# Batches of the last layer sorted by fours of one expert, and the order worked out by GpSimd

## The chip, the cores and the metric

One Trainium2 chip, one core of it. The engines named here are TensorE (matmuls, PE in the profile), ScalarE (ACT), VectorE (DVE), GpSimd (POOL) and SyncE (SP, which only issues DMAs here). The metric is the device time of one execution in microseconds (us), the median of the runs.

## What is computed

x has 32 batches of 128 tokens with 128 features. Four layers are added to it one after the other (h is the x that the layer sees):

```python
# L0: 8 experts and a shared one, all for every batch, weighed by gates of the batch
x = x + (1 - sg) * sum_e g[b, e] * (silu(h @ Wg[e]) * (h @ Wu[e])) @ Wd[e] \
      + sg * (silu(h @ Sg) * (h @ Su)) @ Sd
# L1: gelu(h @ fc1), then 96 shared columns and 32 of expert itok_B_0_15[b]
# L2: x + h @ W[itok_B_0_63[b]] + bias
# L3: the batch's own expert, type_label = itok_B_0_2[b], and a shared one
hg = gelu(h @ Wi0[type_label]); hl = h @ Wi1[type_label]
expert_out = (hg * hl) @ Wo[type_label]
share_out = gelu(h @ sWi0) * (h @ sWi1) @ sWo
weights = softmax(relu(concat(expert_out[:, 0], share_out[:, 0]) @ g0) @ g1)
x = x + expert_out * w0 + share_out * w1
```

The inputs draw itok_B_0_2 from 0, 1 and 2; the weights have five experts.

## The kernel before

x lies in SBUF turned, 128 features on the partitions, 32 x 128 tokens along them. Work goes in groups of four batches (GB = 4, 512 columns; NG = 8 groups, LAST = 7). Float32 precision is had from three matmuls (`three`): every operand is split into a high part (ScalarE, a Copy to fp32r) and a low part (VectorE, value minus high part, `split_lo`, L678), and high x high, low x high and high x low are summed in PSUM.

*Layer 0* runs in rounds: round 0 for the shared expert, rounds 1 to 8 for the eight others. A round has 32 tiles, t = 0 to 31: eight groups by four chunks of 128 hidden features. In a tile TensorE makes gate (psG) and up (psU) of tile s and the down product (psY) of tile s - 4. ScalarE makes silu of psG and the high part of `hid` of the tile before. VectorE multiplies, adds a piece of psY to x, and makes the low part. psG and psU have two banks each, so gate of tile s waits for silu of tile s - 2. SyncE loads a round's weights into `raw` (load_set); the copy that a round uses is split a third at a time in the round before (split_third, third_lo). A later layer's work is done on the side: the weights of the last layer are loaded in four parts into `stage` (load_parts, 1 MB each; `stage` is another name for ebuf), split into h1 by ScalarE (part_high, L507) and VectorE (part_low), and written to w3_split in HBM (store_parts). The first part_high stands in ScalarE's program at tile 13 of round 1, between two evictions.

*Order of the batches.* Before the last layer the batches are sorted so that two neighbours have one expert, as far as they go in pairs; the fourteen pairs of groups 0 to 6 share an expert each, and the four batches of group 7 are taken singly. The order is worked out in round 0 by VectorE in 24 small instructions between its tiles (sort_step), on 32 partitions. Between them SyncE carries a column out to HBM and back as a row, twice, and the result at last (to_rows, order_out). `perm` holds batch and expert by place.

*Last layer.* GpSimd copies the four batches of a group out of x into xg in sorted order (gather), when x3_done says that enough batches have left layer 2. A slot of TensorE (l3_slot) alternates for eight tiles k: expert_in(g, half, i) on even k, shared_in on odd k, with the down products behind them. For the experts one matmul has 256 columns, as two batches share the weights. load_pair(q) brings an expert's six thirds (high and low, 1.5 MB) from w3_split into one of four slots of rbuf. scale, gates and mixing follow in VectorE, GpSimd and ScalarE; SyncE stores the results (store_group) between the loads. Group 7 is done in a form of its own (last_group).

SyncE's queue at the start, after the loads of x, weights and indices: load_parts(0), to_rows twice, order_out, load_set(0, 2, 3), load_set(1, 3, 6), and then set by set. GpSimd's: two iotas, seven copies of fc2's weights into w2 (L412), eight copies of L1's expert columns (L420), then x's first group split (L428, L430), more columns, gather (L444), scale (L456).

Of the kernel before, what the change touches and what calls it, by code (L numbers as in the profile page):

```python
# [18 lines left out]
F32 = mybir.dt.float32  # L19
F32R = mybir.dt.float32r  # L20
I32 = mybir.dt.int32
# [3 lines left out]
P = 128  # L25
B = 32
# [27 lines left out]
GIN = 7  # L54
# [3 lines left out]
PAIRS = 2 * LAST  # L58
# [12 lines left out]
def build_kernel(nc, xt, fside, sgate, idx, wsets, fc1_t, fc1_b, fc2_t, ex_t, tab1, W2, b2,  # L71
                 w3, g0, g1, out):
    with ExitStack() as ctx:
# [42 lines left out]
        col_id = sb("col_id", [B, B], I32)  # L116
        col_f = sb("col_f", [B, B])
        odd_f = sb("odd_f", [B, B // 2])
        left_f = sb("left_f", [B, B])
        e_i = sb("e_i", [B, 1], I32)  # L120
        e_f = sb("e_f", [B, 1])
        same = sb("same", [B, B])
        earlier = sb("earlier", [B, B])
        later = sb("later", [B, B])
        rank_of = sb("rank_of", [B, 8])
        key_row = sb("key_row", [B, B])
        pos_row = sb("pos_row", [B, B])
        at_pos = sb("at_pos", [B, 3, B])
        found = sb("found", [B, 2])
        found_i = sb("found_i", [B, 2], I32)  # L130
# [20 lines left out]
        stage = ebuf[:, :, :].rearrange("p a f -> p (a f)")  # L151
        esb = h1f[:, 2 * F:6 * F].rearrange("p (a j n) -> p a j n", a=2 * 2, j=GB)
# [77 lines left out]
        ids_ok, sort_ok, hop = sem("ids_ok"), sem("sort_ok"), sem("hop")  # L230
        perm_in, xg_done = sem("perm_in"), sem("xg_done")
# [13 lines left out]
        perm_f = nc.dram_tensor("perm_f", (2, B), F32, kind="Internal").ap()  # L245
        perm_i = nc.dram_tensor("perm_i", (2, B), I32, kind="Internal").ap()
# [5 lines left out]
        def _(sp):  # L252
# [43 lines left out]
            def to_rows(row, sorted_by, col, wanted):  # L296

                sp.wait_ge(sort_ok, wanted)
                with nc.allow_non_contiguous_dma(reason="32 numbers"):
                    sp.dma_start(perm_f[row:row + 1, :].rearrange("o b -> b o"), col).then_inc(hop, 16)  # L300
                sp.wait_ge(hop, 16 * (2 * row + 1))
                sp.dma_start(sorted_by[:, :], perm_f[row:row + 1, :].rearrange("o b -> (o b)").partition_broadcast(B)) \
                    .then_inc(hop, 16)

            def order_out():

                sp.wait_ge(sort_ok, 3)
                with nc.allow_non_contiguous_dma(reason="64 numbers"):
                    sp.dma_start(perm_i.rearrange("a b -> b a"), found_i[:, :]).then_inc(hop, 16)
                sp.wait_ge(hop, 16 * 5)  # L310
                sp.dma_start(perm[0:1, :, :], perm_i.rearrange("(o a) b -> o a b", o=1)).then_inc(perm_in, 16)
                sp.wait_ge(perm_in, 16)
# [30 lines left out]
            def load_pair(q):  # L343

                g, pr = q // 2, q % 2
                n = sp.value_load(perm[0:1, 1, 2 * q:2 * q + 1], min_val=0, max_val=E3 - 1)
                if g >= 2:
                    sp.wait_ge(e_done, 4 * (g - 2) + 2 * (pr + 1))
                elif q == 0:
                    sp.wait_ge(d_done, TL0)  # L350
                at = (1 + q % SLOTS) * 2 * WSET
                sp.dma_start(rbuf[:, at:at + 2 * WSET].bitcast(F32),
                             w3_split.rearrange("p (v f) -> p v f", v=THIRDS)[:, bass.ds(n * 3, 3), :]
                             .rearrange("p v f -> p (v f)")).then_inc(pair_in[q % SLOTS], 16)

            def load_single(j):
                n = sp.value_load(perm[0:1, 1, 2 * PAIRS + j:2 * PAIRS + j + 1], min_val=0, max_val=E3 - 1)
# [15 lines left out]
            load_pair(0)  # L373
            load_pair(1)
            load_cats(2)
            load_cats(3)
            load_pair(2)
            load_cats(4)
            load_pair(3)
# [26 lines left out]
        def _(pool):  # L406
            pool.iota(row_id[:, :], pattern=[[0, 1]], base=0, channel_multiplier=1).then_inc(hot_ok, 1)
            pool.iota(col_id[:, :], pattern=[[1, B]], base=0, channel_multiplier=0).then_inc(ids_ok, 1)
# [4 lines left out]
            pool.wait_ge(idx_in, 16)  # L413
# [22 lines left out]
            def gather(g):  # L436

                pool.wait_ge(x3_done, min(4 * (g + 2), B))
# [19 lines left out]
            pool.wait_ge(perm_in, 16)  # L458
# [217 lines left out]
        def _(ve):  # L676
# [76 lines left out]
            def step(n):  # L753
                ve.wait_ge(ids_ok, n)

            def sort_step(t):

                batch = row_f[0:B, 0:1]
                if t == 9:
                    one_hot()  # L760
                if t == 11:
                    step(1)
                    ve.tensor_copy(col_f[:, :], col_id[:, :]).then_inc(ids_ok, 1)
                    ve.tensor_copy(e_f[:, :], e_i[:, :]).then_inc(ids_ok, 1)
                if t == 12:
                    step(3)
                    ve.tensor_scalar(same[:, :], idxf[0:B, 2, :], e_f[:, 0:1], None, ALU.is_equal).then_inc(ids_ok, 1)
                    ve.tensor_scalar(odd_f[:, :], col_f[:, 0:B // 2], 2.0, 1.0, ALU.mult, ALU.add).then_inc(ids_ok, 1)
                if t == 14:
                    ve.tensor_scalar(left_f[:, :], col_f[:, :], -1.0, 2.0 * B, ALU.mult, ALU.add).then_inc(ids_ok, 1)  # L770
                    step(6)
                    ve.scalar_tensor_tensor(out=earlier[:, :], in0=col_f[:, :], scalar=batch, in1=same[:, :],
                                            op0=ALU.is_lt, op1=ALU.mult).then_inc(ids_ok, 1)
                if t == 15:
                    ve.scalar_tensor_tensor(out=later[:, :], in0=col_f[:, :], scalar=batch, in1=same[:, :],
                                            op0=ALU.is_gt, op1=ALU.mult).then_inc(ids_ok, 1)
                    step(8)
                    ve.tensor_reduce(rank_of[:, 2:3], earlier[:, :], mybir.AxisListType.X, ALU.add).then_inc(ids_ok, 1)
                if t == 17:
                    ve.tensor_tensor(later[:, :], later[:, :], left_f[:, :], ALU.mult).then_inc(ids_ok, 1)  # L780
                    step(10)
                    ve.tensor_scalar(earlier[:, 0:B // 2], odd_f[:, :], rank_of[:, 2:3], None, ALU.is_equal) \
                        .then_inc(ids_ok, 1)
                if t == 20:
                    ve.tensor_reduce(rank_of[:, 3:4], later[:, :], mybir.AxisListType.X, ALU.max).then_inc(ids_ok, 1)
                    step(12)
                    ve.tensor_reduce(rank_of[:, 4:5], earlier[:, 0:B // 2], mybir.AxisListType.X, ALU.add) \
                        .then_inc(ids_ok, 1)
                if t == 21:
                    ve.tensor_scalar(rank_of[:, 5:6], rank_of[:, 3:4], -2.0, 4.0 * B, ALU.mult, ALU.add).then_inc(ids_ok, 1)  # L790
                    ve.tensor_scalar(rank_of[:, 6:7], batch, 2.0, 1.0, ALU.mult, ALU.add).then_inc(ids_ok, 1)
                if t == 22:
                    step(15)
                    ve.scalar_tensor_tensor(out=rank_of[:, 5:6], in0=batch, scalar=1.0 / (2 * B), in1=rank_of[:, 5:6],
                                            op0=ALU.mult, op1=ALU.add).then_inc(ids_ok, 1)
                    step(16)
                    ve.tensor_tensor(rank_of[:, 6:7], rank_of[:, 6:7], rank_of[:, 5:6], ALU.subtract).then_inc(ids_ok, 1)
                if t == 23:
                    step(17)
                    ve.scalar_tensor_tensor(out=rank_of[:, 0:1], in0=rank_of[:, 6:7], scalar=rank_of[:, 4:5],  # L800
                                            in1=rank_of[:, 5:6], op0=ALU.mult, op1=ALU.add).then_inc(sort_ok, 1)
# [375 lines left out]
        def _(pe):  # L1177
# [126 lines left out]
            def expert_in(g, half, i):  # L1304

                slot_, cols = 2 * half + i // 2, slice(i // 2 * 2 * P, (i // 2 + 1) * 2 * P)
                if i % 2 == 0:
                    pe.wait_ge(pair_in[slot_], 8 * g + (16 - 8 * half))
# [231 lines left out]
```

## Time and profile before

| | |
|---|---|
| median of 3 runs | 802.85 us (802.8 to 804.12) |
| profiled execution, its own time | 804.64 us |
| its span, first to last instruction | 802.5 us |
| TensorE busy | 795.3 us, 99% |
| VectorE busy | 610.3 us, 76% |
| ScalarE busy | 466.2 us, 58% |
| GpSimd busy | 54.7 us, 7% |
| mean granted TensorE clock | 1.000 |

Busy time is the union of an engine's instructions in the profile; matmuls are pipelined and their ends are modelled, so the spacing of their starts says more than their durations. The span leaves out what lies before the first and after the last instruction of the program.

### The profile page before, as it was taken

What the parts mean: (1) busy time and instruction counts of PE and PEld (TensorE: products, weight loads), DVE (VectorE), ACT (ScalarE), POOL (GpSimd) and SP (SyncE); (2) the same over time, 40 slices, a digit from 0 to 9 for tenths busy, and PEclk for the clock granted to TensorE, in tenths of its full rate; (3) what the DMA queues carried; (4) which work ended last, traced back from release to release, by engine and by line L of the source; (5) the groups of instructions that cost most, each with busy time, mean ns of one, the idle gap of its engine ahead of it and who ended that gap; (6) DMA issues with size and microseconds to landing.
All of it is one profiled execution on the core that took longest, in us unless ns stands there. A gap on an engine that the chain in (4) does not pass through costs nothing.

```text
span 802.5 us, 14107 instructions
## 1 busy us (share of the span) xinstructions
PE 795.3 (99%) x3990; PEld 677.2 (84%) x3990; DVE 610.3 (76%) x1260; ACT 466.2 (58%) x837; POOL 54.7 (7%) x112
## 2 busy tenths in 40 slices
PE   9999999999999999999999999999999999999997
PEld 7888888888888888888888888888889999999996
DVE  6988787788788788778778878878873356677776
ACT  6665665555566556556555656555674356666653
POOL 0300000000000000000000000001001130071500
PEclk9999999999999999999999999999999999999999
DMA  8000201003200000500100230000213645517301
GB/s 300 29 1 2 79 1 41 0 1 102 96 1 16 24 0 0 198 0 0 40 0 0 98 127 1 0 1 0 92 37 151 207 170 170 219 60 288 105 1 54
DMA packets 18101, 54.43 MB, mean 68 GB/s; under 512 B 3236, under 2 KB 12020, under 8 KB 15092
## 3 DMA queue, kind: packets, MB, share of 16 engines
q1 hardware_dynamic: 17604, 53.38, 18.8%
q14 instruction: 50, 0.41, 0.2%
q10 hardware_dynamic: 432, 0.39, 0.2%
q8 instruction: 15, 0.25, 0.1%
HBM read 43.28 MB, written 10.49 MB: 67 GB/s over the span
## 4 chain that ended last, share of the span: by engine, by line
PE 98%; DVE 1%; DMA 0%; ACT 0%; issue 0%; DVEq 0%; ACTq 0%
PE psG L1180 10%; PE psG L1181 10%; PE psG L1182 10%; PE psU L1180 10%; PE psU L1181 10%; PE psU L1182 10%; PE psY L1180 10%; PE psY L1181 10%; PE psY L1182 10%; PE psY L1254 4%; PE psX L1263 1%; PE psG L1325 0%; PE psU L1325 0%; DMA xT<-in_xt 0%; PE psY L1363 0%; DVE hid L1108 0%
## 5 line engine op out<-in xcount | busy, mean ns | idle before, releaser
L487 ACT ACTIVATE act<-psG 128x512 f32<-128x512 f32 x288 | 172.2, 598 | 237.3 <-PE psG L1182 230.8
L725 DVE TENSOR_TENSOR hid<-act,psU 128x512 f32<-128x512 f32 x288 | 197.5, 686 | 110.6 <-ACT act L487 104.3
L678 DVE TENSOR_TENSOR rbuf<-hid,rbuf 128x512 fp32r<-128x512 f32 x288 | 196.9, 684 | 0.0
L493 ACT ACTIVATE rbuf<-hid 128x512 fp32r<-128x512 f32 x288 | 179.5, 623 | 1.7 <-DVE hid L725 1.5
L1180 PE MATMUL psG<-xhi,rbuf 128*128 128x512 f32 (+1 forms) x379 | 142.3, 375 | 0.0
L1181 PE MATMUL psG<-xhi,rbuf 128*128 128x512 f32 (+1 forms) x379 | 141.1, 372 | 0.0
L1180 PE MATMUL psU<-xhi,rbuf 128*128 128x512 f32 (+1 forms) x379 | 141.0, 372 | 0.0
L1181 PE MATMUL psU<-xhi,rbuf 128*128 128x512 f32 (+1 forms) x379 | 141.0, 372 | 0.0
L1182 PE MATMUL psG<-xlo,rbuf 128*128 128x512 f32 (+1 forms) x379 | 140.9, 372 | 0.0
L1182 PE MATMUL psU<-xlo,rbuf 128*128 128x512 f32 (+1 forms) x379 | 140.9, 372 | 0.0
L1180 PE MATMUL psY<-rbuf 128*128 128x512 f32 x288 | 112.1, 389 | 0.0
L1181 PE MATMUL psY<-rbuf 128*128 128x512 f32 x288 | 112.0, 389 | 0.0
L1182 PE MATMUL psY<-rbuf 128*128 128x512 f32 x288 | 112.0, 389 | 0.0
L706 DVE SCALAR_TENSOR_TENSOR xT<-psY,gates,xT 128x128 f32<-128x128 f32 x288 | 98.7, 344 | 2.2 <-PE psY L1182 2.2
L1180 PEld LDWEIGHTS psU<-xhi,rbuf 128*128 128x128 f32 x379 | 71.5, 189 | 12.6
L1182 PEld LDWEIGHTS psU<-xlo,rbuf 128*128 128x128 f32 x379 | 71.6, 189 | 12.5
L1180 PEld LDWEIGHTS psG<-xhi,rbuf 128*128 128x128 f32 x379 | 71.7, 189 | 12.3
L1181 PEld LDWEIGHTS psU<-xhi,rbuf 128*128 128x128 f32 x379 | 71.5, 189 | 12.4
L1182 PEld LDWEIGHTS psG<-xlo,rbuf 128*128 128x128 f32 x379 | 71.4, 188 | 12.4
L1181 PEld LDWEIGHTS psG<-xhi,rbuf 128*128 128x128 f32 x379 | 71.6, 189 | 12.2
L1180 PEld LDWEIGHTS psY<-rbuf 128*128 128x128 f32 x288 | 54.1, 188 | 11.5 <-DVE xT L706 0.2
L1182 PEld LDWEIGHTS psY<-rbuf 128*128 128x128 f32 x288 | 54.1, 188 | 11.2
(160 smaller groups left out, 772.0 us busy)
## 6 DMA issues: line engine op xcount, KB each, us to landing
rbuf<-w_split SPq DMA_DIRECT2D x14, 1536.0 KB, 6.3
w_split<-h SPq DMA_DIRECT2D x4, 2048.0 KB, 10.0
raw<-in_wsets SPq DMA_DIRECT2D x9, 768.0 KB, 5.3
ebuf<-in_w SPq DMA_DIRECT2D x4, 1024.0 KB, 5.4
wcat<-in_W SPq DMA_DIRECT2D x32, 64.0 KB, 2.1
out_x<-h SPq DMA_DIRECT2D x30, 64.0 KB, 1.6
xT<-in_xt SPq DMA_DIRECT2D x7, 256.0 KB, 6.0
raw<-in_w SPq DMA_DIRECT2D x2, 768.0 KB, 5.3
```

The lines of the kernel that those rows point to most:

```text
L487: sc.activation(act[:, c % 2, :], psG[c % 2][:, :], ACT.Silu).then_inc(silu_done, 1)
L493: sc.activation(ring((s - 1) // FC % 2, k, 0), hid[:, k, :], ACT.Copy).then_inc(hi_done, 1)
L678: ve.tensor_tensor(dst, value, hi.bitcast(F32), ALU.subtract).then_inc(done, 1)
L706: ve.scalar_tensor_tensor(out=xb, in0=psY[s // FC % 2][:, c * P:(c + 1) * P], scalar=gates[:, bass.ds(T - 8, 1)], in1=xb, op0=ALU.mult, op ...
L725: ve.tensor_tensor(hid[:, c, :], act[:, c % 2, :], psU[c % 2][:, :], ALU.mult).then_inc(mul_done, 1)
L1180: pe.matmul(bank_, whi, mhi, start=start, stop=False)
L1181: pe.matmul(bank_, wlo, mhi, start=False, stop=False)
L1182: return pe.matmul(bank_, whi, mlo, start=False, stop=stop)
L1254: mm = pe.matmul(psY[half][:, c * P:(c + 1) * P], w2[:, half, c, i, :], h1[:, half, i, c * P:(c + 1) * P], start=i == 0, stop=i == FC - 1)
L1263: mm = pe.matmul(psX[half][:, j * P:(j + 1) * P], wcat[:, half, j, :], xT[:, bass.ds(g * GT + j * P, P)], start=True, stop=True)
```

## The change

The batches are sorted so that groups 0 to 4 hold four batches of one expert each (QUADS = 5); groups 5 and 6 hold two pairs each, group 7 four batches taken singly. In groups 0 to 4 a product of the expert is one matmul of 512 columns in place of two of 256. Nine weight loads take the place of fourteen (LOADS); a slot of rbuf is freed by the whole group. The slots of the last layer are written out one by one in TensorE's program instead of a loop over pairs.

The order is worked out by GpSimd alone, at the head of its queue, on partition 0, in squares of 32 x 32 numbers that lie along the partition. These lie in `stage`, some rows in xg. Sums along a row are made by halving (sum_along). VectorE's sort_step and SyncE's trips through HBM are gone, and one small load (e_i). SyncE now issues load_set(0, 2, 3) first, waits for the order, then issues load_parts(0) and load_set(1, 3, 6). gather(g) waits for more batches.

```diff
-GIN = 7
+GIN = 6
-PAIRS = 2 * LAST
+QUADS = 5
+LOADS = QUADS + 2 * (LAST - QUADS)
...
+        square = [stage[0:1, n * B * B:(n + 1) * B * B] for n in range(3)]
+        rows = xg[0:1, 5 * GT:6 * GT].rearrange("p (n b) -> p n b", b=B)
...
-                sp.dma_start(e_i[:, :], idx[2:3, :].rearrange("o b -> b o")).then_inc(g_in, 16)
...
+            load_set(0, 2, 3)
+            sp.wait_ge(perm_ok, 2)
             load_parts(0)
-            to_rows(0, key_row, rank_of[:, 0:1], 1)
-            to_rows(1, pos_row, rank_of[:, 1:2], 2)
-            order_out()
-            load_set(0, 2, 3)
             load_set(1, 3, 6)
...
+            def load_expert(q):
+
+                g, at = (q, GB * q) if q < QUADS else (QUADS + (q - QUADS) // 2, 2 * q + 2 * QUADS)
+                n = sp.value_load(perm[0:1, 1, at:at + 1], min_val=0, max_val=E3 - 1)
+                if q >= SLOTS:
+
+                    sp.wait_ge(e_done, 4 * (q - SLOTS) + 4)
+                elif q == 0:
+                    sp.wait_ge(d_done, TL0)
...
-            for g in range(2, LAST):
-                load_pair(2 * g)
-                if g in (4, 6):
-                    store_group(g - 4, g - 3)
-                load_pair(2 * g + 1)
-                if g in (4, 6):
-                    store_group(g - 3, g - 2)
+            for q in range(SLOTS, LOADS):
+                load_expert(q)
+                if q in (5, 6, 7, 8):
+                    store_group(q - 5, q - 4)
...
+            def sum_along(into, n, width, done):
+
+                grid_, w, i = grid(n, width), width // 2, 0
+                while w >= 1:
+                    pool.wait_ge(sort_ok, done + i)
+                    pool.tensor_tensor(grid_[:, :, 0:w] if w > 1 else into.unsqueeze(2), grid_[:, :, 0:w],
+                                       grid_[:, :, w:2 * w], ALU.add).then_inc(sort_ok, 1)
+                    w, i = w // 2, i + 1
...
+                pool.iota(id_row[:, :], pattern=[[1, B]], base=0, channel_multiplier=0).then_inc(step, 1)
+                pool.iota(square[0].bitcast(I32).rearrange("p (a b) -> p a b", a=B), pattern=[[1, B], [-1, B]],
+                          base=0, channel_multiplier=0).then_inc(step, 1)
+                pool.wait_ge(idx_in, 16)
+                pool.tensor_copy(expert, idxs[0:1, 2, :]).then_inc(step, 1)
...
+                pool.wait_ge(step, 5)
+                pool.tensor_tensor(grid(0), down_rows(expert), along(expert), ALU.subtract).then_inc(step, 1)
+                pool.tensor_scalar(grid(1), grid(2), 0.0, None, ALU.is_gt).then_inc(step, 1)
...
+                pool.wait_ge(step, 11)
+                pool.tensor_tensor(grid(1), grid(1), grid(0), ALU.mult).then_inc(step, 1)
+                sum_along(rank, 1, B, 12)
...
+                pool.tensor_tensor(grid(1), grid(1), along(left), ALU.mult).then_inc(step, 1)
+                pool.tensor_tensor(grid(2), grid(2), along(left), ALU.mult).then_inc(step, 1)
+                sum_along(quad_key, 1, B, 38)
+                sum_along(pair_key, 2, B, 43)
...
+                sum_along(found_b, 0, B, 68)
+                sum_along(found_e, 2, B, 73)
+                pool.wait_ge(step, 78)
+                pool.tensor_copy(perm[0:1, 0, :], found_b).then_inc(perm_ok, 1)
+                pool.tensor_copy(perm[0:1, 1, :], found_e).then_inc(perm_ok, 1)
+
+            order_of_batches()
 
             pool.wait_ge(l1w_in, 48)
...
-                pool.wait_ge(x3_done, min(4 * (g + 2), B))
+                pool.wait_ge(x3_done, min(4 * (g + 4), B) if g < QUADS else B)
...
-                        sort_step(t)
+                        if t == 9:
+                            one_hot()
...
+                if g < QUADS:
+                    if i == 0:
+                        pe.wait_ge(pair_in[g % SLOTS], 16 * (g // SLOTS + 1))
+                    for bank_, q, free, done in ((psG, 0, gelu3, g3), (psU, 1, mul3, u3)):
+                        reach(pe, free, 8 * g + (2 * i - 1))
+                        three(bank_[0][:, :], pair_w(g % SLOTS, q, 0, i), pair_w(g % SLOTS, q, 1, i),
+                              xs(half, 0), xs(half, 1), True, True).then_inc(done, 1)
+                    return
...
-            l3_slot(1, 1)
-            with pe.Fori(1, NPAIR - 1) as p:
-                for half in range(2):
-                    l3_slot(2 * p + half, half, p - 1)
-            l3_slot(NG - 2, 0, NPAIR - 2)
+            for g in range(1, LAST):
+                l3_slot(g, g % 2, g // 2 - 1 if g >= 2 else None)
```

In all the new order has 80 instructions: 7 iotas and copies (2 of 1024 elements, 5 of 32), 17 tensor_scalar (6 of 1024, one of 256, one of 512, 9 of 32) and 56 tensor_tensor (12 of 1024, one of 256, one of 512, 5 of 32 outside the sums; six sums over rows of 32 with 512, 256, 128, 64 and 32 elements in their five steps; one over rows of 8 and one over rows of 16). Nearly each waits for the result of the step before.

## Rows read from the trace of the kernel before

**Rows 1.** The page: busy time of the engines, and shares of the ending chain.
```profile
PE 795.3 (99%) x3990; PEld 677.2 (84%) x3990; DVE 610.3 (76%) x1260; ACT 466.2 (58%) x837; POOL 54.7 (7%) x112
...
PE 98%; DVE 1%; DMA 0%; ACT 0%; issue 0%; DVEq 0%; ACTq 0%
```
**Rows 2.** Timeline of TensorE, round 1 (start us, duration us, engine, line, operation).
```profile
99.74 0.39 PE L1180 MATMUL psG<-xhi,rbuf 128*128 128x512 f32 x1
...
101.78 0.39 PE L1180 MATMUL psG<-xhi,rbuf 128*128 128x512 f32 x1
...
103.82 0.39 PE L1180 MATMUL psG<-xhi,rbuf 128*128 128x512 f32 x1
```
**Rows 3.** Timeline of TensorE, last layer: 17 of 256, then nine of 512.
```profile
699.86 0.28 PE L1181 MATMUL psG<-xhi,rbuf 128*128 128x256 f32 x1
...
701.89 0.40 PE L1180 MATMUL psG<-xhi,rbuf 128*128 128x512 f32 x1
...
703.28 0.39 PE L1180 MATMUL psY<-xhi,rbuf 128*128 128x512 f32 x1
...
703.96 0.28 PE L1180 MATMUL psG<-xhi,rbuf 128*128 128x256 f32 x1
```
**Rows 4.** Windows, VectorE's instructions of L678 alone, from 21 to 101 us.
```profile
21.00:101.00 80.00, 33.10 (x49) 1.00 0.07 23
```
**Rows 5.** Timeline of SyncE's queue.
```profile
14.52 0.34 SPq L283 DMA_DIRECT2D idxs<-in_idx  x1
14.90 0.34 SPq L286 DMA_DIRECT2D ebuf<-in_w  x1
...
79.53 0.22 SPq L311 DMA_DIRECT2D perm<-perm_i  x1
```
**Rows 6.** DMA issues with time to landing: the page, and those into ebuf.
```profile
g0s<-in_g SPq DMA_DIRECT2D x1, 128.0 KB, 6.8
...
DMA to landing us min/median/max: 5.2/5.6/7.9
```
**Rows 7.** GpSimd's instructions by line (duration ns min/median/max, first and last start us).
```profile
L412 POOL COPY w<-w x7: 504/507/967, 19.6 to 23.6; 128x384 f32<-128x384 f32 x7
...
L420 POOL COPY w<-xg x32: 290/296/754, 24.0 to 640.7; 128x128 f32 x32
...
L430 POOL TENSOR_TENSOR xlo<-xT,xhi x1: 1297/1297/1297, 554.3 to 554.3; 128x512 fp32r<-128x512 f32 x1
...
L456 POOL TENSOR_SCALAR h<-h,gw x16: 601/700/1397, 708.5 to 752.4; 128x128 f32<-128x128 f32 x16
```
**Rows 8.** Timeline of GpSimd and VectorE near 554 us.
```profile
553.24 1.01 POOL L428 CAST xhi<-xT 128x512 fp32r<-128x512 f32 x1 [526.33 <-DVE xT L706]
...
554.33 1.30 POOL L430 TENSOR_TENSOR xlo<-xT,xhi 128x512 fp32r<-128x512 f32 x1
...
555.11 1.07 DVE L678 TENSOR_TENSOR rbuf<-hid,rbuf 128x512 fp32r<-128x512 f32 x1
```
**Rows 9.** Timeline of ScalarE near the first part_high (L507).
```profile
99.60 0.63 ACT L507 ACTIVATE h<-ebuf 128x512 fp32r<-128x512 f32 x1
100.62 0.60 ACT L487 ACTIVATE act<-psG 128x512 f32<-128x512 f32 x1 [0.40 <-PE psG L1182]
```
**Rows 10.** The last layer: a gather, SyncE's last weight load, gate matmuls of slots 4 and 6.
```profile
666.39 0.96 POOL L444 COPY xg<-xT 128x128 f32 x2 [8.09 <-DVE xT L870]
...
753.15 0.36 SPq L352 DMA_DIRECT2D rbuf<-w_split  x1
...
734.11 0.34 PE psX L1379 x4
...
768.76 0.34 PE psX L1379 x4
```
**Rows 11.** Timeline of TensorE near the start.
```profile
7.78 0.63 PE L1180 MATMUL psG<-xhi,rbuf 128*128 128x512 f32 x1
...
10.34 0.40 PE L1180 MATMUL psG<-xhi,rbuf 128*128 128x512 f32 x1
```

More of the change, by code:

```diff
@@ L115, in build_kernel @@
         row_f = sb("row_f", [E2, 1])
[L116 to L130, printed above, removed]
+        id_row = sb("id_row", [1, B], I32)
         perm = sb("perm", [1, 2, B], I32)
@@ L229, in build_kernel @@
         part_in, part_hi, part_lo, part_out = sem("part_in"), sem("part_hi"), sem("part_lo"), sem("part_out")
-        ids_ok, sort_ok, hop = sem("ids_ok"), sem("sort_ok"), sem("hop")
-        perm_in, xg_done = sem("perm_in"), sem("xg_done")
+        sort_ok, perm_ok, xg_done = sem("sort_ok"), sem("perm_ok"), sem("xg_done")
         pair_in = [sem(f"pair_in{i}") for i in range(SLOTS)]
@@ L371, in store_group @@
                     store(g, j)
-            load_pair(0)
-            load_pair(1)
+            load_expert(0)
+            load_expert(1)
             load_cats(2)
             load_cats(3)
-            load_pair(2)
+            load_expert(2)
             load_cats(4)
-            load_pair(3)
+            load_expert(3)
             load_cats(5)
@@ L407, in _, with row, down_rows, along @@
             pool.iota(row_id[:, :], pattern=[[0, 1]], base=0, channel_multiplier=1).then_inc(hot_ok, 1)
-            pool.iota(col_id[:, :], pattern=[[1, B]], base=0, channel_multiplier=0).then_inc(ids_ok, 1)
+            def row(n):
+                return rows[0:1, n, :]
+            def down_rows(ap, width=B):
+                return ap.unsqueeze(2).to_broadcast([1, B, width])
+            def along(ap, width=B):
+                return ap.unsqueeze(1).to_broadcast([1, B, width])
+            def grid(n, width=B):
+                return square[n][:, 0:B * width].rearrange("p (a b) -> p a b", a=B)
@@ L456, in scale @@
                             pool.tensor_scalar(v, v, gw[:, w, n:n + 1], None, ALU.mult).then_inc(scaled, 1)
-            pool.wait_ge(perm_in, 16)
+            pool.wait_ge(perm_ok, 2)
             pool.wait_ge(w2_ready, B)
@@ L751, in one_hot @@
                 ve.tensor_scalar(hot[:, :, :], idxf[:, 0:2, :], row_f[:, 0:1], None, ALU.is_equal).then_inc(hot_ok, 1)
[L753 to L801, printed above, removed]
-                if t == 27:
-                    ve.wait_ge(sort_ok, 1)
-                    ve.wait_ge(hop, 32)
-                    ve.tensor_scalar(same[:, :], key_row[:, :], rank_of[:, 0:1], None, ALU.is_lt).then_inc(ids_ok, 1)
-                    step(18)
-                    ve.tensor_reduce(rank_of[:, 1:2], same[:, :], mybir.AxisListType.X, ALU.add).then_inc(sort_ok, 1)
-                if t == 30:
-                    ve.wait_ge(hop, 64)
-                    ve.tensor_scalar(at_pos[:, 2, :], pos_row[:, :], row_f[0:B, 0:1], None, ALU.is_equal) \
-                        .then_inc(ids_ok, 1)
-                    step(19)
-                    ve.tensor_tensor(at_pos[:, 0, :], at_pos[:, 2, :], col_f[:, :], ALU.mult).then_inc(ids_ok, 1)
-                if t == 31:
-                    ve.tensor_tensor(at_pos[:, 1, :], at_pos[:, 2, :], idxf[0:B, 2, :], ALU.mult).then_inc(ids_ok, 1)
-                    step(21)
-                    ve.tensor_reduce(found[:, :], at_pos[:, 0:2, :], mybir.AxisListType.X, ALU.add).then_inc(ids_ok, 1)
-                    step(22)
-                    ve.tensor_copy(found_i[:, :], found[:, :]).then_inc(sort_ok, 1)
@@ L1312, in expert_in @@
                         c = 2 * (i % 2) + n
-                        mm = three(bank_[0][:, n * 2 * P:(n + 1) * 2 * P], pair_w(slot_, q, 0, c), pair_w(slot_, q, 1, c),
-                                   xs(half, 0)[:, cols], xs(half, 1)[:, cols], True, True)
+                        mm = three(bank_[0][:, n * 2 * P:(n + 1) * 2 * P], pair_w(load % SLOTS, q, 0, c),
+                                   pair_w(load % SLOTS, q, 1, c), xs(half, 0)[:, cols], xs(half, 1)[:, cols], True, True)
                     mm.then_inc(done, 1)
@@ L1348, in expert_down @@
                     reach(pe, e_out, g)
+                if g < QUADS:
+                    three(psY[1][:, :], pair_w(g % SLOTS, 2, 0, i), pair_w(g % SLOTS, 2, 1, i),
+                          ehid(i, 0), ehid(i, 1), i == 0, i == FC - 1).then_inc(e_done, 1)
+                    return
+                load, cols = first_load(g) + i // 2, slice(i // 2 * 2 * P, (i // 2 + 1) * 2 * P)
                 for n in range(2):
                     c = 2 * (i % 2) + n
-                    mm = three(psY[1][:, cols], pair_w(slot_, 2, 0, c), pair_w(slot_, 2, 1, c),
+                    mm = three(psY[1][:, cols], pair_w(load % SLOTS, 2, 0, c), pair_w(load % SLOTS, 2, 1, c),
                                ehid(i, 0)[:, n * 2 * P:(n + 1) * 2 * P], ehid(i, 1)[:, n * 2 * P:(n + 1) * 2 * P],
```

95 lines of the change are left out of this document (67 added, 28 removed).

## Prediction, on record before the result

> **What bounds the kernel now.** I read the page first. TensorE is busy nearly the whole span and makes up almost all of the chain that ended last [rows 1]. Then the timeline of TensorE: in the first layer one tile of nine matmuls of 512 columns starts every 2.04 us (99.74, 101.78, 103.82), so 0.227 us a matmul, with no gap [rows 2]. The reader is to see that nothing but TensorE's own stream sets the time up to the last 15 us: a change gains only if it shortens that stream, and loses if it makes it wait. So I price what TensorE saves, and then look for the work that must now be ready earlier or is ready later.
>
> **What TensorE saves.** In the last layer an expert's product runs in pairs: two matmuls of 256 columns where five groups now get one of 512. Seventeen matmuls of 256 columns lie between 699.86 and 701.89, 0.1194 us each; nine of 512 between 701.89 and 703.96, 0.230 us each [rows 3]. A replaced pair costs 0.2388 us and its successor 0.230, or at best the 0.227 of the first layer [rows 2]. A group has 4 chunks x 3 products x 3 passes = 36 such pairs, so 180 in five groups: 180 x 0.0088 = 1.6 us. From below I take the first six of the nine, 701.89 to 703.28, 0.232 each: 1.2 us; from above 0.227: 2.1 us. The columns stay the same; only a remainder of each short matmul is saved. Five weight loads to SBUF fewer (9 instead of 14) hide behind the computing as before. The written-out loop I price at nothing: the chain holds TensorE for 98% of the span with loop and all [rows 1].
>
> **What VectorE loses.** Its small sort instructions in the first round go. They bought TensorE no time before, since the stream stood at 2.04 us a tile: 0 us.
>
> **What GpSimd gets.** By the diff 80 instructions on one partition: 56 tensor_tensor with 19,872 elements in all (12 of 1024 elements, the rest halving sums and small rows), 17 tensor_scalar with 7,200 (6 of 1024), and 7 iotas and copies with 2,208. One copy of 384 elements took at least 504 ns and one of 128 took 290 [rows 7]: 0.84 ns an element and 183 ns fixed. The tensor_tensor of 512 took 1297 [rows 7]: (1297 - 183) / 512 = 2.18 ns an element. The partition count differs (128 there, 1 here); an instruction's elements lie along the partition, so I keep the price. A tensor_scalar with a constant isn't in the trace. Bounds: the copy's 0.84 below; above, the tensor_scalar by a column, 601 ns for 128 [rows 7], 3.27 an element. I take 2.18: one input should cost no more than two, and the row of the same name is dearer than a copy. The sum:
> two inputs 19,872 x 2.18 = 43.3 us; tensor_scalar 7,200 x 2.18 = 15.7 (6.0 to 23.5); iotas and copies 1.9; fixed 80 x 0.183 = 14.6; about 59 waits for its own earlier result at 0.08 (the cast at 553.24 ended at 554.25, the tensor_tensor behind it began at 554.33 [rows 8]) = 4.7. Together 80 us, bounds 70.5 and 88.
> The Trainium skill says of the same price, in "GPSIMD Engine Reference", section 4.1, that one-input work on GpSimd runs at roughly line rate. By it the sum would be 70.5 instead of 80 us, and the end of the order some 10 us earlier; the column form at 601 ns for 128 elements against a copy's 290 speaks against it, the constant form no row shows.
>
> **The lock.** VectorE's subtraction of two SBUF tensors and a GpSimd instruction don't run together. The tensor_tensor of GpSimd stood from 554.33 to 555.63; the subtraction of VectorE that began at 555.11 took 1.07 us where others take 0.68, and a copy of 128 on GpSimd goes from 290 up to 754 [rows 7, 8]. Between 21 and 101 us VectorE makes 49 such subtractions (33.1 us busy, 0.68 each [rows 4], spaced at 0.61 when queued). Each holds GpSimd up by 0.61 us when it has work that reads, less when it is in its fixed part or waits for itself: 0.45 to 0.61, so 22 to 30 us in these 80; I take 26.
>
> **When the order is there.** The indices' DMA is issued at 14.52 [rows 5]; a neighbour lands after 6.8 us [rows 6], so the work starts at about 21. By 101 it has had 80 us, of which 54 are its own; 26 of 80 remain. What then happens to the cover decides (next part): VectorE stands by then, so the rest runs unhindered, and the order is ready at 127 us (bounds: 70.5 and 22 give 113.5; 88 and 30 give 139). Before, it was in place from the DMA of 79.53 on [rows 5].
>
> **Who waits for it.** Four things are moved behind it. (1) SyncE: load_parts(0), issued at 14.90 before [rows 5], now stands behind the wait for perm_ok, because the sort's squares lie in `stage`. (2) Behind that in SyncE's queue is load_set(1, 3, 6), needed at tile 9 of round 2, which is 136.5 + 18.4 = 155 us by the tile spacing: at 127 it is in time. Set 2 goes out earlier than before. (3) On GpSimd's queue the 15 copies into w2 are behind it; the layer that reads them starts near 600 us. (4) gather() now waits for 4 (g + 4) batches: group 4 for all 32, which is at 666.4 [rows 10]; four copies later (2.7 us) it is done, groups 5 and 6 by 674.5, long before ScalarE splits them. In the last layer SyncE's last weight load stands behind the stores as before (753.15 [rows 10]); it lands some 6 us later, and its user is tile 4 of slot 6, about two tiles ahead of the gate at 768.76 (slots are (768.76 - 734.11) / 2 = 17.3 us long [rows 10]), so 764: covered by 4 us.
> So (1) is what counts. ScalarE reads `stage` in part_high at tile 13 of round 1, at 99.60 [rows 9], between two evictions. It is in order: while it waits, the silu of tile 46 (100.62 [rows 9]) waits too. TensorE needs that silu for the gate matmul of tile 48 at 103.82 [rows 2]. Silu 0.60 and part_high 0.63 ahead of it [rows 9] put the last harmless landing at 102.6. A load of this size lands 5.6 us after issue (5.2 to 7.9 [rows 6]), so the order has to be ready by 97.0. What it is late goes onto TensorE's stream one for one: 127 + 5.6 - 102.6 = 30 us. Bounds: 113.5 gives 16.5, 139 gives 42.
>
> **After the wait.** Early in the run TensorE's matmuls of 512 columns stand 0.43 us apart (six from 7.78 to 10.34: the 1.2 GHz level [rows 11]), later 0.227 (2.4 GHz [rows 2]). Six at that rate cost 2.56 - 1.36 = 1.2 us more. A wait of 30 us may bring this back; I take 1.2, bounds 0 and 2.4.
>
> **Sum.** 30.4 + 1.2 - 1.6 = +30.0 us. Bounds: 16.5 + 0 - 2.1 = +14.4 and 42 + 2.4 - 1.2 = +43.2. The span before is 802.5, the profiled execution's own time 804.64, 1.8 above the median of 802.85. On the median the forecast is 833 us, its own range 817 to 846.
>
> **Rivals.**
> 1. The order is in time (the other side). If a partition alone makes GpSimd's two-input work as cheap as a copy (0.84 ns), the sum falls by 26.6 to 54, with constants at 0.84 to 44; with 26 us of lock it ends near 91 to 101. It decides at 97. Then only the 1.6 us is left: 801.2, or with the bounds 800.7 to 801.9. For it: no row has one partition with many elements. Against: the 32x32 iota and the copies cost by elements.
> 2. The order is in time, or nearly, but VectorE pays for the lock. A 1024-element tensor_tensor stands 0.183 + 2.23 = 2.4 us; with one subtraction of 0.61 between two of them a tile takes 3.0 us instead of 2.04. Twelve such cost 12 x 0.98 = 11.8 us, less the 3 us that ScalarE and VectorE run ahead: +8.8 - 1.6, so 810 us. In the main case this loss is there too but swallowed, since the load's landing, not the tile count, sets the end. The rule is in the Trainium skill, "SBUF — State Buffer", section "The single rule": the pair of ports is held for a whole instruction, the other blocks. The 1.07 us of [rows 8] agrees.
> 3. A small lateness: the true price lies just under my lower bounds, the order is ready at 97 to 113, 803 to 817 us.
> 4. Dearer still: broadcast and strided patterns cost more than the dense 512 of the row (1.3 times: 13 us more), 847 to 865 us.
>
> **How the numbers follow.** Main case 0.69, rival 1 0.10, rival 2 0.03, rival 3 0.11, rival 4 0.07. The range of 8 in 10 runs from 806 (most of rivals 2 and 3) to 850 (the near part of rival 4). A measurement of this kernel can tell about 0.2%, 1.6 us, from no change. Rival 1's 1.6 us lies at that edge, so it is split: faster 0.06, same 0.05 with a sliver of rival 3, slower 0.89.
>
> **What the profile after would show.** Main case: ScalarE idle just before the first part_high until the DMA `ebuf<-in_w` lands, near 133 us; SyncE's wait ended by GpSimd near 127; TensorE's only long gap at about 104 to 134, with 0.43 us spacings behind it; GpSimd's 1024-element tensor_tensor at 2.3 to 2.5 us, more where the lock bites; later rounds at 2.04 us a tile; groups 0 to 4 of the last layer 0.3 us shorter each. Wrong would be: the SyncE wait ended before 97 (price of GpSimd), subtractions above 2 us with tiles at 3 us and no ScalarE wait (rival 2), or a last layer shortened by more than 2.1 us.

## The result and the profile after

The change made the kernel slower: 818.75 us median of 6 runs (817.38 to 820.54) against 802.92 us, ratio 1.019 (1.0179 to 1.0201), so +15.8 us. The forecast was 833 us, range 806 to 850. The profiled execution took 817.38 us, the shortest of the six; its span of 815.6 us is 13.1 us longer than that of before. The traces therefore account for 13.1 us; the other 2.7 us up to the medians' difference lie in executions that no trace shows.

Lines of kernel.py have moved: L791 is the product, L744 the subtraction `split_lo`, L772 the addition to x, L553 the silu, L573 part_high, L1179 to L1181 the three matmuls. The page, parts 1, 2 and 4, against [rows 1]:

```profile
PE 796.7 (98%) x3810; PEld 669.3 (82%) x3810; DVE 624.7 (77%) x1236; ACT 465.6 (57%) x837; POOL 140.7 (17%) x191
...
PEclk9998999999999999999999999999999999999999
...
PE 84%; POOL 11%; DMA 1%; SPq 1%; DVE 1%; issue 1%; ACT 0%; DVEq 0%; ACTq 0%; POOLq 0%
```

GpSimd, which was not named in the ending chain before [rows 1], now holds 11% of it: the chain runs from the last instruction back through TensorE to a load, from there to SyncE's wait, and from there through the whole order of the batches to the landing of the indices. The fourth slice shows a granted clock below full.

GpSimd's last two instructions of the order, SyncE's issue behind it, then ScalarE at the first part_high (against [rows 5, 9]):

```profile
111.42 0.20 POOL L472 CAST perm<-xg 1x32 int32<-1x32 f32 x1
111.57 0.20 POOL L473 CAST perm<-xg 1x32 int32<-1x32 f32 x1
```
```profile
111.80 0.33 SPq L271 DMA_DIRECT2D ebuf<-in_w  x1
```
```profile
116.46 0.63 ACT L573 ACTIVATE h<-ebuf 128x512 fp32r<-128x512 f32 x1 [6.74 <-DMA ebuf<-in_w]
117.00 0.58 ACT L553 ACTIVATE act<-psG 128x512 f32<-128x512 f32 x1
```

The order is ready at 111.8, the load lands at 116.4, and part_high, at 99.60 before, starts at 116.46, 16.9 us later; ScalarE stood only 6.74 us for it. So more than half of the delay was there before ScalarE came to wait. It is in TensorE's waits and in its timeline (the waits of TensorE that are over 1.5 us in sum; then the rows with idle time before them):

```profile
PE psY L1179 <- DVE xT L772: 7.8, 4, 4.0
PE psG L1179 <- ACT act L553: 3.6, 1, 3.6
```
```profile
31.92 0.47 PE L1179 MATMUL psY<-rbuf 128*128 128x512 f32 x1 [1.08 <-DVE xT L772]
...
69.19 0.77 PE L1179 MATMUL psY<-rbuf 128*128 128x512 f32 x1 [3.97 <-DVE xT L772]
69.75 0.63 PE L1180 MATMUL psY<-rbuf 128*128 128x512 f32 x1
70.18 0.63 PE L1181 MATMUL psY<-rbuf 128*128 128x512 f32 x1
70.60 0.63 PE L1179 MATMUL psG<-xhi,rbuf 128*128 128x512 f32 x1
...
106.95 0.47 PE L1179 MATMUL psY<-rbuf 128*128 128x512 f32 x1 [1.29 <-DVE xT L772]
...
117.63 0.50 PE L1179 MATMUL psG<-xhi,rbuf 128*128 128x512 f32 x1 [3.62 <-ACT act L553]
117.97 0.39 PE L1180 MATMUL psG<-xhi,rbuf 128*128 128x512 f32 x1
118.20 0.40 PE L1181 MATMUL psG<-xlo,rbuf 128*128 128x512 f32 x1
...
120.76 0.48 PE L1179 MATMUL psY<-rbuf 128*128 128x512 f32 x1 [1.46 <-DVE xT L772]
```

Behind the 3.97 us matmuls stand 0.43 us apart (the 1.2 GHz level of [rows 11]) up to 74.9 us; the granted clock from 66.5 to 74 us was 0.60 of full. Behind the 3.62 us, at the late load, they stand 0.23 apart from the second on. Before, all these matmuls stood 0.227 apart and no wait of TensorE on VectorE's addition was there. What VectorE and GpSimd did just before the gap of 3.97 us (timelines):

```profile
63.40 2.03 DVE L744 TENSOR_TENSOR rbuf<-hid,rbuf 128x512 fp32r<-128x512 f32 x1
65.36 2.83 DVE L744 TENSOR_TENSOR rbuf<-raw,rbuf 128x512 fp32r<-128x512 f32 x1
68.11 0.67 DVE L791 TENSOR_TENSOR hid<-act,psU 128x512 f32<-128x512 f32 x1
```
```profile
62.04 2.85 POOL L437 TENSOR_TENSOR ebuf<-ebuf 1x1024 f32<-1x1024 f32 x1
64.96 2.67 POOL L439 TENSOR_TENSOR ebuf<-ebuf,xg 1x1024 f32<-1x1024 f32 x1
67.60 2.80 POOL L440 TENSOR_TENSOR ebuf<-ebuf,xg 1x1024 f32<-1x1024 f32 x1
```

Two subtractions in a row, 0.68 us each when alone, took 2.03 and 2.83 us: each waited for the GpSimd instruction that had begun before it. All twelve subtractions that began inside one of the twelve GpSimd tensor_tensor of 1024 elements ended 0.54 to 0.56 us after its end. The tile has no room for that.

The n-th silu in both traces gives the account of TensorE's delay (after minus before): -0.1 us at 30 us; +1.2 at 34; +1.6 from 43 to 63; +8.5 from 67 to 97; +10.0 for the silu of 98.58, the last one ahead of the late part_high; +15.7 from tile 50 to the end of layer 1; +13.1 from slot 6 of the last layer on (the gate matmul of 768.76 [rows 10] now at 781.86). The step from 8.5 to 10.0 holds the 1.29 us of 106.95, a wait on VectorE's addition that ended before ScalarE came to stand at 109.7. So: 10.1 us lost beside the order, 5.7 us at the late load, 2.6 us won in the last layer. (The expectations below that name 8.5 or 8.6 and 7.2 us count 1.6 us of the first loss with the second.)

### The profile page after: what moved, and what is told of

Read it like the earlier page. It is cut to its first block, busy times and chain, and to the rows that moved or that the text cites. A ratio compares the mean times of both kernels' runs of the same rounds, so it can differ in the third digit from the quotient of the medians.

```text
span 815.6 us, 13703 instructions
## 1 busy us (share of the span) xinstructions
PE 796.7 (98%) x3810; PEld 669.3 (82%) x3810; DVE 624.7 (77%) x1236; ACT 465.6 (57%) x837; POOL 140.7 (17%) x191
## 4 chain that ended last, share of the span: by engine, by line
PE 84%; POOL 11%; DMA 1%; SPq 1%; DVE 1%; issue 1%; ACT 0%; DVEq 0%; ACTq 0%; POOLq 0%
PE psG L1179 9%; PE psG L1180 9%; PE psG L1181 9%; PE psU L1179 9%; PE psU L1181 9%; PE psU L1180 9%; PE psY L1179 8%; PE psY L1181 8%; PE psY L1180 8%; PE psY L1253 4%; POOL ebuf L389 3%; PE psX L1262 1%; DMA idxs<-in_idx 1%; DMA ebuf<-in_w 1%; PE psG L1335 0%
## 5 line engine op out<-in xcount | busy, mean ns | idle before, releaser
L553 ACT ACTIVATE act<-psG 128x512 f32<-128x512 f32 x288 | 172.2, 598 | 238.7 <-PE psG L1181 229.7
L791 DVE TENSOR_TENSOR hid<-act,psU 128x512 f32<-128x512 f32 x288 | 197.3, 685 | 113.0 <-ACT act L553 110.0
L744 DVE TENSOR_TENSOR rbuf<-hid,rbuf 128x512 fp32r<-128x512 f32 x288 | 212.3, 737 | 0.0
L1179 PE MATMUL psG<-xhi,rbuf 128*128 128x512 f32 (+1 forms) x359 | 139.4, 388 | 3.6 <-ACT act L553 3.6
L1180 PE MATMUL psG<-xhi,rbuf 128*128 128x512 f32 (+1 forms) x359 | 137.7, 384 | 0.0
L1179 PE MATMUL psU<-xhi,rbuf 128*128 128x512 f32 (+1 forms) x359 | 137.7, 384 | 0.0
L1181 PE MATMUL psG<-xlo,rbuf 128*128 128x512 f32 (+1 forms) x359 | 137.6, 383 | 0.0
L1180 PE MATMUL psU<-xhi,rbuf 128*128 128x512 f32 (+1 forms) x359 | 137.6, 383 | 0.0
L1181 PE MATMUL psU<-xlo,rbuf 128*128 128x512 f32 (+1 forms) x359 | 137.4, 383 | 0.0
L1179 PE MATMUL psY<-rbuf 128*128 128x512 f32 x288 | 113.0, 392 | 7.9 <-DVE xT L772 7.8
L1181 PE MATMUL psY<-rbuf 128*128 128x512 f32 x288 | 112.5, 391 | 0.0
L772 DVE SCALAR_TENSOR_TENSOR xT<-psY,gates,xT 128x128 f32<-128x128 f32 x288 | 98.6, 344 | 2.2 <-PE psY L1181 2.2
L1179 PEld LDWEIGHTS psG<-xhi,rbuf 128*128 128x128 f32 x359 | 68.0, 189 | 17.0 <-ACT act L553 4.0
L1179 PEld LDWEIGHTS psU<-xhi,rbuf 128*128 128x128 f32 x359 | 67.8, 189 | 13.4 <-DVE hid L791 0.2
L1181 PEld LDWEIGHTS psG<-xlo,rbuf 128*128 128x128 f32 x359 | 67.7, 189 | 13.3
L1180 PEld LDWEIGHTS psU<-xhi,rbuf 128*128 128x128 f32 x359 | 67.8, 189 | 13.2
L1181 PEld LDWEIGHTS psU<-xlo,rbuf 128*128 128x128 f32 x359 | 67.8, 189 | 13.2
L1180 PEld LDWEIGHTS psG<-xhi,rbuf 128*128 128x128 f32 x359 | 67.9, 189 | 12.9
L1179 PEld LDWEIGHTS psY<-rbuf 128*128 128x128 f32 x288 | 54.3, 189 | 21.0 <-issue 9.9
```

The lines of the kernel that those rows point to most:

```text
L553: sc.activation(act[:, c % 2, :], psG[c % 2][:, :], ACT.Silu).then_inc(silu_done, 1)
L744: ve.tensor_tensor(dst, value, hi.bitcast(F32), ALU.subtract).then_inc(done, 1)
L772: ve.scalar_tensor_tensor(out=xb, in0=psY[s // FC % 2][:, c * P:(c + 1) * P], scalar=gates[:, bass.ds(T - 8, 1)], in1=xb, op0=ALU.mult, op ...
L791: ve.tensor_tensor(hid[:, c, :], act[:, c % 2, :], psU[c % 2][:, :], ALU.mult).then_inc(mul_done, 1)
L1179: pe.matmul(bank_, whi, mhi, start=start, stop=False)
L1180: pe.matmul(bank_, wlo, mhi, start=False, stop=False)
```

## The experiments

Each ran on a chip beside the kernel before. Time is the median, the ratio is to the kernel before.

| run | what | us | ratio (95%) |
|---|---|---|---|
| e1_own_squares | nobody in layer 0 waits for the order | 813.78 | 1.0126 (1.0108 to 1.0145) |
| e2_fours_no_order | fours, no order | 800.72 | 0.9969 (0.9958 to 0.9981) |
| e3_order_alone | order, last layer of before | 821.55 | 1.0228 (1.0214 to 1.0242) |
| e4_short_ops | e1, pieces of 256 | 801.66 | 0.9975 (0.9966 to 0.9984) |
| e5_short_in_stage | pieces of 256, wait kept | 830.11 | 1.0336 (1.032 to 1.0352) |
| e6_pairs_no_order | pairs, no order | 802.92 | 0.9999 (0.999 to 1.0008) |
| e7_own_squares_late | e1, started in round 2 | 812.68 | 1.0111 (1.0096 to 1.0127) |
| e8_pieces_512 | e1, pieces of 512 | 803.86 | 1.001 (1.0001 to 1.0019) |
| e9_pieces_128 | e1, pieces of 128 | 800.46 | 0.997 (0.9958 to 0.9982) |
| e10_scalar_pieces | e1, only tensor_scalar cut | 810.15 | 1.0084 (1.0069 to 1.0099) |
| e11_tensor_pieces | e1, only tensor_tensor cut | 802.0 | 0.9984 (0.9974 to 0.9993) |

**The wait or the ports: e1.**

```diff
-        square = [stage[0:1, n * B * B:(n + 1) * B * B] for n in range(3)]
+        square = [w2f[0:1, (n + 1) * B * B:(n + 2) * B * B] for n in range(3)]
...
+            load_parts(0)
             load_set(0, 2, 3)
-            sp.wait_ge(perm_ok, 2)
-            load_parts(0)
             load_set(1, 3, 6)
...
+            sp.wait_ge(perm_ok, 2)
             load_expert(0)
...
+            pool.wait_ge(perm_ok, 2)
             pool.wait_ge(l1w_in, 48)
```


> The whole change, but the sort's three squares lie in a part of w2 that nobody else uses until the order is done; load_parts(0) is issued at the start of SyncE's queue again, and SyncE waits for the order only ahead of the last layer's first weight load. So nothing in the first layer waits for the order; GpSimd's instructions and their places are the same. Theory A (only the late load costs): 802.9 - 2.6 = 800.3 us. Theory B (in the profile after, VectorE and GpSimd holding each other up cost TensorE 8.5 us before the late load cost another 7.2): 802.9 + 8.5 - 2.6 = 808.8 us, somewhat more if the last 10 us of the order, which now also run beside a busy VectorE, meet it badly; TensorE's gap of about 4 us at 65 us stays, with matmul spacings of 0.43 us behind it.

Measured 813.78: theory A falls, and theory B's 808.8 was 5 us too low. The profile has no wait of ScalarE on a DMA of ebuf. The largest of TensorE's waits in e1:

```profile
PE psY L1181 <- DVE xT L774: 7.6, 4, 2.9
```

They are of the same kind as in the kernel after; the one at 107 us, where the order runs on beside a busy VectorE, is now 2.88 us long instead of 1.29. Taking the wait for the order away won 5.0 us of 18.4 (15.8 and the 2.6 of the last layer).

**The parts alone: e2, e3, e6.** e2 and e6 leave the order out, so that most batches get a wrong expert in the last layer, at the same sizes; the diff of the order's part is (its deleted lines are left out here)

```diff
-            order_of_batches()
+            pool.iota(perm[0:1, 0, :], pattern=[[1, B]], base=0, channel_multiplier=0).then_inc(perm_ok, 1)
+            pool.iota(perm[0:1, 1, :], pattern=[[0, B]], base=0, channel_multiplier=0).then_inc(perm_ok, 1)
+            pool.wait_ge(idx_in, 16)
```

e3 and e6 have the last layer of before: load_pair, expert_in and expert_down with two matmuls of 256 columns, and the loop over slots.

> The last layer in fours of the change, no order at all: perm is filled by two iotas (batches 0 to 31 in their own order, expert 0 for every one), so the experts of the last layer are wrong for most batches; its work and DMAs have the same sizes. Both theories: 802.9 - 2.6 = 800.3 us (2.6 us is what the profile after wins back from the last layer on). If the prediction's 1.6 us were right and the rest of the 2.6 came from elsewhere: 801.3.

> The new order and its place in the queues, with the last layer of before: pairs, 14 weight loads, the loop over slots (fours of one expert are two pairs of it). Both theories: 2.6 us above the kernel after, so 818.8 + 2.6 = 821.4 us. If the last layer in fours itself cost something elsewhere, it comes out below that.

> The last layer of before (pairs), and no order at all, neither VectorE's nor GpSimd's: perm is filled by two iotas (batches in their own order, expert 0 for all), so the experts are wrong for most batches. If VectorE's 24 small sort instructions and SyncE's trips cost TensorE nothing before: 802.9 us. If they cost something: below 802 us. The difference to e2_fours_no_order is what fours are worth by themselves: 2.4 us expected (1.6 in the prediction).

800.72, 821.55 and 802.92. The three fit: fours are worth 2.2 us by e6 less e2 and 2.8 us by e3 less the kernel after; the order costs 18.0 us (e2 against the kernel after); and VectorE's sort cost nothing before that this can tell (0.9999, 0.999 to 1.0008).

**The length of one instruction: e4, e8, e9.** A helper cuts each instruction over the squares into rows:

```diff
+            def pieces(out, ins):
+
+                if len(out.shape) == 2:
+                    return [(out, ins)]
+                w = out.shape[2]
+                rows_ = max(1, min(B, CAP // w))
+                return [(out[:, a:a + rows_, :], [v[:, a:a + rows_, :] for v in ins]) for a in range(0, B, rows_)]
```


> As e1_own_squares, but each GpSimd instruction over more than 256 elements is cut into pieces of 256 (eight rows of 32), so none holds the shared ports for more than about 0.9 us. Theory A: 800.3 us as e1. Theory B, if long instructions are what TensorE loses by: between 800.3 (no loss left) and 803; the order is ready some 10 us later than in e1, which costs nothing here. If it is the total time of contention and not the length of one instruction: about as e1, 809.

> As e4_short_ops with pieces of 512 elements (tensor_tensor 1.3 us, tensor_scalar 1.5 us alone). VectorE has 2.04 us a tile for 1.47 us of work and is some 3 us ahead of TensorE's need. One piece of 1.3 to 1.5 us and one subtraction of 0.61 us fit into a tile of 2.04 us, so by the length of one instruction nearly nothing is lost: 801 to 803 us, with the loss, if there is one, at the tiles in which VectorE has a second subtraction (third_lo, part_low). If total contention counted it would be 809 or more.

> As e4_short_ops with pieces of 128 elements. e4 still lost 1.1 us of the first layer against its own start. If the length of one instruction sets that, it falls to under 0.5 us: 801.0 us against 801.7. The order is ready later, about 160 us, which nobody waits for.

813.78 with whole instructions, 803.86 with 512 (a little above what was expected), 801.66 with 256, 800.46 with 128. e9's order is done only at 156 us, 44 us later than in the kernel after, and GpSimd is busy with it for 131 us instead of 87. TensorE's waits of e9, all of them:

```profile
PE psY L1213 <- DVE xlo L778: 1.5, 3, 0.7
PE psG L1252 <- DVE act L871: 1.1, 1, 1.1
PE psG L1238 <- ACT xhi L572: 0.4, 1, 0.4
```

None is on VectorE's addition. By the silus, 14.0 us are lost in layer 0 in e1, 3.8 in e8, 1.1 in e4, 0.3 in e9. What VectorE waited in all while the order ran (the time of its subtractions above 0.68 us each) was 20.5, 14.5, 14.0 and 6.7 us; the longest subtraction took 2.84, 1.78, 1.24 and 0.96 us. e4 waited as much in all as e8 and lost less than a third as much, so it isn't the total that counts most but how long one instruction can hold a subtraction back. The rest of the difference of e4 and e9 lies in the first 12 us and varies between executions: e4's lie at 800.3 to 800.5 or at 801.6 to 802.9, e9's at 800.3 to 800.6 or at 801.8 to 802.1, so their medians alone would show no difference.

**Which instructions: e10, e11.** The helper leaves the tensor_tensor (`two`, e10) or the tensor_scalar (`one`, e11) whole; against e4, e10 is

```diff
-                made = pieces(out, [a, b])
+                made = [(out, [a, b])]
```


> As e1_own_squares, but only the tensor_scalar instructions over 256 elements are cut into pieces of 256 (they took 3.1 us for 1024); the twelve tensor_tensor of 1024 elements (2.4 us) and the sums stay whole. If the loss comes mainly from the longest holders, the 3.1 us ones: 804 us. If two tensor_tensor of 2.4 us in a row beside a tile with a second subtraction do it (the 4 us gap of the profile after stands beside them): 808 to 812.

> The other half: as e1_own_squares, but only tensor_tensor instructions over 256 elements are cut into pieces of 256; the six tensor_scalar of 1024 elements (3.1 us) stay whole. If whole tensor_tensor make most of the loss: 803 to 805 us. If tensor_scalar do: 808 to 812.

810.15, and 802.0, which is below the 803 to 805 expected. By the silus, 10.1 of the 14.0 us of e1 stay in layer 0 with the tensor_scalar cut, 0.9 with the tensor_tensor cut: it takes whole tensor_tensor. Whole tensor_scalar, though longer, cost nothing by themselves (e4 has 1.1) and add some 4 us only beside whole tensor_tensor; why is not shown. The kernel after shows why they are harmless by themselves. GpSimd, then VectorE:

```profile
21.51 2.29 POOL L408 TENSOR_TENSOR ebuf<-xg 1x1024 f32<-1x1024 f32 x1
23.77 3.21 POOL L409 TENSOR_SCALAR ebuf<-ebuf 1x1024 f32<-1x1024 f32 x1
...
28.14 2.78 POOL L414 TENSOR_SCALAR ebuf<-ebuf 1x1024 f32<-1x1024 f32 x1
```
```profile
21.95 2.40 DVE L744 TENSOR_TENSOR xlo<-xT,xhi 128x512 fp32r<-128x512 f32 x1
...
25.13 0.68 DVE L744 TENSOR_TENSOR rbuf<-hid,rbuf 128x512 fp32r<-128x512 f32 x1
...
26.59 0.67 DVE L744 TENSOR_TENSOR rbuf<-hid,rbuf 128x512 fp32r<-128x512 f32 x1
...
28.50 1.21 DVE L744 TENSOR_TENSOR rbuf<-hid,rbuf 128x512 fp32r<-128x512 f32 x1
```

Under the tensor_tensor (21.51 to 23.80) the subtraction of 21.95 took 2.40 us: it ran after GpSimd's end. Under the tensor_scalar (23.77 to 26.98) two subtractions, 1.4 and 2.8 us into it, ran in 0.68 and 0.67 as if alone; the one that began 0.36 us into the next was done 1.57 us into it, so it was let in after about 0.9 us. In the whole trace ten subtractions began more than 1 us into one of the six tensor_scalar of 1024 elements; all took 0.67 or 0.68 us.

**Another place: e7.** `pool.wait_ge(mul_done, 2 * TILES + 4)` ahead of the order of e1.

> As e1_own_squares (full-length instructions, nobody waits), but GpSimd starts the order only after tile 68 (round 2, near 147 us). If the loss of e1 is the price of long GpSimd instructions beside any round of the first layer: 810 to 815 us as e1. If it belongs to round 0, where VectorE also splits x and makes the small copies: about 801 us.

812.68, with 11.2 us lost in layer 0 by the silus: the loss isn't a matter of round 0.

**Late but harmless at the ports: e5.** Pieces of 256, with the squares in `stage` and SyncE's wait as in the change.

> Pieces of 256 elements as in e4_short_ops, but the squares lie in stage and SyncE waits for the order ahead of load_parts(0), as in the change. This takes VectorE's and TensorE's loss at the ports away and makes the order later: it was ready at 131 us in e4, and here some 4 us earlier, as VectorE stands from about 104 us on. The prediction's rule (what counts is the landing of the load against 102.6 us, losses before it are swallowed, plus 1.2 us of clock): landing near 132, so +29 +1.2 -2.6 us: 831 us. If losses at the ports and the late load simply add (8.6 + 7.2 in the change), it would be 802.9 + 7.2 - 2.6 and the lateness by 16 us more: 823 us or less.

830.11. Here TensorE's delay goes from -0.6 us at 12 us to -0.2 at 97: only some 0.3 us were lost beside the order by then. Then ScalarE and TensorE of e5:

```profile
126.40 0.63 ACT L605 ACTIVATE h<-ebuf 128x512 fp32r<-128x512 f32 x1 [26.64 <-DMA ebuf<-in_w]
```
```profile
127.56 0.79 PE L1211 MATMUL psG<-xhi,rbuf 128*128 128x512 f32 x1 [23.52 <-ACT act L585]
128.16 0.63 PE L1212 MATMUL psG<-xhi,rbuf 128*128 128x512 f32 x1
128.58 0.63 PE L1213 MATMUL psG<-xlo,rbuf 128*128 128x512 f32 x1
```

The landing at 126.4 is 23.8 us past 102.6; the delay after it is 26.2. In the kernel after: 116.4, 13.8 past, delay 15.7. In both cases the whole delay of layer 0 is the lateness of the load and some 2 us behind it, although one had lost 10.1 us before and the other next to nothing. The order was ready at 121.6, earlier than the 127 that I expected: GpSimd ran its last 18 us beside a standing VectorE.

## Why the prediction was right, and where it was off

The direction, the place of the wait and its rule held; the size was forecast at nearly twice the measured (30 against 15.8 us). The main case's own terms failed at one point: it had the order ready at 113.5 us at the earliest, and it was ready at 111.8, which is rival 3's condition. That 818.75 us still lies inside the main case's 817 to 846 (and above rival 3's 817) is in part luck: the 2.7 us that no trace shows lift it over that edge. Two signs named beforehand came out otherwise as well: the last layer became shorter by more than 2.1 us, and the gap at the late load was neither the only long one of TensorE nor the longest.

*TensorE's saving* was mis-sized: 1.6 us (1.2 to 2.1) against 2.2 to 2.8 by the runs and 2.6 by the traces. Nine matmuls of a tile in a quad slot:

```profile
716.16 0.39 PE L1179 MATMUL psG<-xhi,rbuf 128*128 128x512 f32 x1
...
718.20 0.39 PE L1179 MATMUL psG<-xhi,rbuf 128*128 128x512 f32 x1
```

2.04 us for nine, 0.2267 each, the spacing of the first layer [rows 2]. The term took 0.230 from a stretch between matmuls of 256 columns [rows 3]. Those nine belong to the shared expert, which the change doesn't touch; they, too, went to 0.2267, which I had not counted: (0.2388 - 0.2267) x 36 = 0.44 and (0.230 - 0.2267) x 36 = 0.12 us a group, 2.8 us for five.

*VectorE's sort, weight loads, moved queues*: nothing, as said (e6; no wait on pair_in, raw or gather beyond those of before).

*The sum of GpSimd's own work*: 80 us about held, though by terms that make up for each other. A tensor_tensor of 1024 elements took 1.9 to 2.4 us at its shortest (2.4 forecast); a tensor_scalar 2.8 to 3.2 (2.4), so my guess between the bounds was low. With the shortest time of each shape in the traces that run the order, and the gaps between, the work behind the indices comes to 77 to 79 us, an estimate (79 forecast: 80 less the iota of 1.1 us that ran before them). From the indices at 20.08 to 111.77 are 91.7 us, which leaves 13 to 14 us of waiting.

*The lock* is the step that failed in size. I charged GpSimd with 0.45 to 0.61 us for each subtraction, 26 us by 101; it paid 13 to 14 in all. VectorE paid too, which the sum for the order's end did not have. Its subtractions from 21 to 101 us, against [rows 4]:

```profile
21.00:101.00 80.00, 46.82 (x43) 0.96 0.00 1
```

43 took 46.8 us, which is 18 us more than 43 x 0.68. One lock, two who wait: I read this as the waiting being shared out between them, which no run tests by itself. With 13 instead of 26 the order is ready near 113, and the rule gives 113 + 4.6 (the landing) - 102.6 + 1.2 - 2.6 = +14 us; the spans differ by 13.1. This is no second proof, as the 13 come from the time at which the order was ready.

*Who waits for it*: the 102.6 us and the rule "one for one" held in two kernels whose losses before it were 10.1 and some 0.3 us: a landing 10.0 us later made the delay 10.5 us longer. "Swallowed" was right too, for the kernel after. But it also means that taking the wait away gives little back: rival 2, the price at the ports, then stands by itself. I had it at 8.8 us for twelve instructions; e1 shows 14.0 us in layer 0. Its mechanism was right (subtractions above 2 us are there, and tiles such as the one of 3.35 us between VectorE's products of 59.19 and 62.54), its sum left out the tiles with two subtractions and the fall of the clock (19 matmuls of e1 stand 0.43 apart, which is 3.8 us).

*After the wait*: 1.2 us of lower clock; measured 1.9 in the kernel after (15.7 less 13.8), but not for that reason: its matmuls stood 0.23 apart behind the wait, and one gap of 1.46 us is a wait on VectorE's addition. In e5 it is 2.4 us, with 0.43 us spacings as forecast. In the kernel after the clock fell at 66 to 74 us instead, which no step had.

The rule of the Trainium skill in "SBUF — State Buffer", section "Who interferes with whom", that the pair of ports is held for a whole instruction, agrees with tensor_tensor here (2.40 us beside 2.29). It doesn't with tensor_scalar, which let a subtraction in after some 0.9 us of 2.78; the measurement decides. The Trainium skill, "GPSIMD Engine Reference", section 4.1, has one-input work at roughly line rate; the cast of 1024 elements took 1.04 us, but a tensor_scalar of 1024 took 2.8 to 3.2 us, and again the measurement decides.

## The version that beats both

e9_pieces_128 computes the whole change and runs in 800.46 us, 0.3% below the kernel before (0.997, 0.9958 to 0.9982), as fast as fours without any order (e2, 800.72). It needs two things: squares where no load waits for them, and GpSimd instructions short enough that VectorE's room in a tile (2.04 us less 1.47 of work) holds the wait. e5 and e1 show that one of the two alone is not enough (830.11 and 813.78 us).

## What to carry to other kernels

Work put on an idle GpSimd beside a VectorE that reads two SBUF tensors a tile was priced twice here: by when it is done, with waiting on both sides (13 and 18 us), and by how long one of its instructions can hold VectorE against the slack of one tile. The second went from 14.0 to 0.3 us by cutting instructions, at no cost since nobody waited for the result; with somebody waiting it cost 11.4 us more than whole ones (e5 against the kernel after). When scratch is laid over a buffer, its next load waits for the scratch: look up who reads that buffer first, and count from there.

## What the runs showed of the hardware

- A GpSimd tensor_tensor on one partition with 1024 elements took 1.9 to 2.4 us where it was not held up, about the same per element as one of 128 partitions with 512 (1.30 us).
- A VectorE subtraction of two SBUF tensors that began inside such an instruction ended some 0.55 us after it (twelve of twelve in the kernel after).
- A GpSimd tensor_scalar of 1024 elements took 2.8 to 3.2 us. It held such a subtraction back only near its start: one that began 0.36 us into it was let in at about 0.9 us, and all ten that began after 1 us took 0.67 or 0.68.
- Behind standstills of TensorE of 3.97 us (kernel after, granted clock 0.60 over 66.5 to 74 us) and 2.91 us (e1, 0.69 over 64 to 72 us) matmuls stood 0.43 us apart; behind one of 3.62 us (117.63 us in the kernel after) they stood 0.23 apart from the second on, at a granted clock of 1.00. What makes the difference is not shown.
- Matmuls of 512 columns stood 0.2267 us apart among their own kind and 0.230 between stretches of 256 columns.
